# A fused attention and feed-forward layer: weight casts paced by feed-forward progress, 52 direct weight tiles, fuller last-LayerNorm slots

**Profile.** The page is one execution under the profiler, slowest core; times in us unless marked ns, Lnnn a source line. Parts: engine busy times, 40 slices in busy tenths (PEclk is TensorE's granted clock), DMA queues, the critical chain, the costliest instruction groups (busy, mean ns, idle before and its releaser), DMA issues.

```text
span 3657.1 us, 57112 instructions; the slowest of 8 cores (3643.3 to 3657.1 us)
## 1 busy us (share of the span) xinstructions
PE 3338.5 (91%) x19492; PEld 1588.4 (43%) x19800; DVE 2533.2 (69%) x2870; ACT 1900.3 (52%) x2298; POOL 140.9 (4%) x272
## 2 busy tenths in 40 slices
PE   5777778889998998999999998999999999999996
PEld 4555533334443443444444433444444444444442
DVE  6888867668887789888888779888888532221002
ACT  6888845456664555666665554666655322222100
POOL 1111100000001100000000100000000000000000
PEclk9898889999999999999999999999999999999998
DMA  9999998884479874444446994444443465445444
GB/s 116 114 115 116 114 161 167 166 167 139 139 171 208 138 158 147 146 136 139 141 134 158 218 241 147 145 140 139 136 136 124 141 190 182 155 150 155 149 146 138
DMA packets 161036, 550.74 MB, mean 151 GB/s; under 512 B 17208, under 2 KB 17232, under 8 KB 160624
## 3 DMA queue, kind: packets, MB, share of 16 engines
q1 hardware_dynamic: 122256, 415.37, 36.8%
q0 software_dynamic: 38496, 131.70, 27.9%
HBM read 619.40 MB, written 125.83 MB: 204 GB/s over the span
## 4 chain that ended last, share of the span: by engine, by line
PE 62%; DMA 27%; DVE 5%; issue 3%; ACT 1%; POOL 0%; DVEq 0%; SPq 0%; ACTq 0%; POOLq 0%
PE fps L430 41%; PE fps L451 15%; DMA wc<-wgH 13%; DMA w_sb<-wc 6%; DMA w_sb<-wdH 4%; DMA wc<-w_sb 4%; PE cps L495 2%; DVE es_sb L803 2%; PE sps L549 1%; PE qps L526 1%; ACT es_sb L711 1%; DVE zs_sb L784 1%; DVE zs_sb L781 1%; PE qps L538 1%; PE qps L532 1%
## 5 line engine op out<-in xcount | busy, mean ns | idle before, releaser
L430 PE MATMUL fps<-xn_sb,w_sb 128*128 128x512 bf16 x7989 | 1817.1, 383 | 71.0 <-DMA w_sb<-wc 57.0
L430 PEld LDWEIGHTS fps<-xn_sb,w_sb 128*128 128x128 bf16 x8192 | 788.5, 99 | 1044.6 <-issue 148.9
L451 PE MATMUL fps<-gated_sb,w_sb 128*128 128x512 bf16 x3992 | 909.5, 381 | 31.0 <-DMA w_sb<-wdH 23.5
L711 ACT ACTIVATE es_sb<-es_sb 128x4096 bf16<-128x4096 bf16 x238 | 858.0, 3605 | 0.5 <-DVE es_sb L773 0.4
L451 PEld LDWEIGHTS fps<-gated_sb,w_sb 128*128 128x128 bf16 x4096 | 391.6, 98 | 513.6 <-issue 66.1
L773 DVE TENSOR_TENSOR es_sb<-q_sb,kd_sb 128x4096 bf16<-128x4096 bf16 x238 | 543.6, 2285 | 45.7 <-PE cps L495 41.6
L803 DVE TENSOR_TENSOR es_sb<-es_sb,u_sb 128x4096 bf16<-128x4096 bf16 x238 | 545.5, 2292 | 25.5 <-DVE u_sb L799 0.9
L590 ACT ACTIVATE e_sb<-fps 128x512 f32<-128x512 f32 x256 | 152.3, 595 | 759.0 <-PE fps L430 758.6
L814 DVE TENSOR_TENSOR m_sb<-m_sb,fps 128x512 bf16<-128x512 bf16 x256 | 175.1, 684 | 426.7 <-ACT m_sb L604 426.6
L784 DVE TENSOR_TENSOR zs_sb<-zs_sb 128x1024 bf16<-128x1024 bf16 x558 | 262.1, 470 | 58.7 <-DVE zs_sb L781 0.5
L495 PE MATMUL cps<-es_sb,wout_sb 128*64 128x512 bf16 x1164 | 184.6, 414 | 116.7 <-DVE es_sb L803 85.8
(11 more groups left out here) (72 smaller groups left out, 1909.3 us busy)
## 6 DMA issues: line engine op xcount, KB each, us to landing
w_sb<-wc SPq DMA_DIRECT2D x663, 512.0 KB, 3.6
w_sb<-wdH POOLq DMA_DIRECT2D x104, 512.0 KB, 11.2
wc<-w_sb SPq DMA_DIRECT2D x65, 512.0 KB, 11.2
wc<-wgH POOLq DMA_DIRECT2D x64, 512.0 KB, 20.3
wc<-wuH POOLq DMA_DIRECT2D x63, 512.0 KB, 20.3
yT<-gated_sb SPq DMA_DIRECT2D x16, 1024.0 KB, 7.0
xs_sb<-xH POOLq DMA_DIRECT2D x32, 256.0 KB, 8.2
x2w<-xs_sb SPq DMA_DIRECT2D x32, 256.0 KB, 4.8
```

Source lines behind the costliest of these rows:

```text
L430: mm = t.matmul(out=fps[(i + 2) % 4].ap(), lhsT=w_sb[n % RING].ap()[:, ft * 128:(ft + 1) * 128], rhs=xn2_sb[w % 2].ap()[:, ft * W:(ft + 1) ...
L451: mm = t.matmul(out=fps[2 + dt % 2].ap(), lhsT=w_sb[n % RING].ap()[:, sh * 128:(sh + 1) * 128], rhs=gated[:, h * W:(h + 1) * W], start=(h ...
L711: a.activation(out=es, in_=es, func=AF.Exp, scale=0.125).then_inc(sem["exp_done"], 1)
```

**Starting point.**

| quantity | value |
|---|---|
| device time, median of 3 runs | 3662.63 us (3659.53 to 4154.52) |
| time of the profiled execution | 3658.62 us |
| its span on the slowest core | 3657.1 us |
| TensorE busy | 3338.5 us (91%) |
| VectorE busy | 2533.2 us (69%) |
| ScalarE busy | 1900.3 us (52%) |
| GpSimd queue's share of the 16 DMA engines | 27.9% (131.70 MB) |
| SyncE queue's share of the 16 DMA engines | 36.8% (415.37 MB) |
| TensorE waiting for `w_sb<-wc` at line 430 | 57.0 us |
| TensorE waiting for `w_sb<-wdH` at line 451 | 23.5 us |

**Task.**

```python
def attn(x, Wqkv, bqkv, Wout, bout):          # per token: 32 heads attend to each other
    qkv = einsum('nlck,cki->nlci', x.reshape(N, L, 32, 64), Wqkv) + bqkv
    q, k, v = split(qkv, 3)
    attn = softmax(einsum('nlcd,nled->nldce', q, k) / 8)   # one 32 x 32 map for each d
    ctx = einsum('nldcm,nlcd->nldm', attn, v).transpose(0, 1, 3, 2)
    return einsum('nlck,ko->nlco', ctx, Wout) + bout
def ffn(x, w_gate, w_up, w_down):             # 2048 -> 8192 -> 2048
    return (silu(x @ w_gate.T) * (x @ w_up.T)) @ w_down.T
x = x + layernorm(attn(layernorm(x)))
x = x + layernorm(ffn(layernorm(x)))
```

**Patch.** Casts 0 to 88 are issued as before, as soon as the fourth one before has landed. Each later one first waits for a count of finished feed-forward tiles: one cast for each 2.4 tiles. All 192 tiles are cast: up to tile 139 in the first block, from tile 140 in the second. Tiles 140 to 191 are read directly in the first block; no ring buffer is stored any more, and from the second block on every tile comes from `wc`. Slots 2 to 6 of each block hold 22 tiles in place of 16 or 17, the other gate and up slots fewer. The loads of x take another place in GpSimd's queue.

```diff
+FINISH_TILES = 22
+FINISH_IN = {2: (0,), 3: (1, 2), 4: (3, 4), 5: (5, 6), 6: (7,)}
-PRECAST = 127
-UNSTORED = 40
+PRECAST = 140
+LEAD = 88
 def first_group(m):
-    if m <= GU_SLOTS:
-        return m * GU // GU_SLOTS
-    return GU + (m - GU_SLOTS) * (GRP - GU) // (WSLOTS - GU_SLOTS)
+    if m > GU_SLOTS:
+        return GU + (m - GU_SLOTS) * (GRP - GU) // (WSLOTS - GU_SLOTS)
+    heavy = sum(q in FINISH_IN for q in range(m))
+    share = GU - FINISH_TILES
+    plain = GU_SLOTS - len(FINISH_IN)
+    return heavy * FINISH_TILES // len(FINISH_IN) + (m - heavy) * share // plain
 def direct(w, i):
-    return i >= PRECAST if w == 0 else w == 1 and i >= GRP - UNSTORED
-def stored(w, i):
-    return direct(w, i) and (w == 1 or i < GRP - UNSTORED)
+    return w == 0 and i >= PRECAST
+def paced(n):
+    if n < PRECAST:
+        return 12 * (n - LEAD) // 5
+    return GRP + 2 + 12 * (n - PRECAST) // 5
+def slot_of(n):
+    w, i = divmod(n, GRP)
+    return G0 + WSLOTS * w + max(m for m in range(WSLOTS) if first_group(m) <= i)
 def pool_order():
     order = []
     for s in range(XR, NS):
-        order.append((8 * s - 22, "x", s))
-    for n in range(PRECAST):
-        order.append((n / 1.1 - 10 if n < 90 else G0 + 2 + (n - 90) / 1.6, "cast", n))
-    for g in range(G0, G0 + 2 * WSLOTS):
-        for _, w, i in groups_of(g):
-            if direct(w, i):
-                order.append((g - 1, "direct", GRP * w + i))
+        order.append((8 * s - 20, "x", s))
+    for n in range(GRP):
+        order.append((min(n / 1.1 - 7, G0) if n <= LEAD else slot_of(max(1, paced(n))), "cast", n))
+    for i in range(PRECAST, GRP):
+        order.append((slot_of(i - RING) + 0.5, "direct", i))
     return [(kind, n) for _, kind, n in sorted(order)]
 # GpSimd's queue
                     b = n % RING
                     p.wait_ge(sem["ffn_mm"], n - RING + 1)
-                    if store_count(n):
-                        p.wait_ge(sem[f"w_out{b}"], 16 * store_count(n))
                     p.dma_start(out=w_sb[b].ap(), in_=w_source(n % GRP)).then_inc(sem[f"w_cast{b}"], 16)
                     continue
                 b = n % CAST_SEMS
+                if n > LEAD:
+                    p.wait_ge(sem["ffn_mm"], max(1, paced(n)))
                 if n >= CAST_SEMS:
                     p.wait_ge(sem[f"cast{b}"], 16 * (n // CAST_SEMS))
 # SyncE's queue
-                if store_count(n):
-                    s.wait_ge(sem[f"w_out{b}"], 16 * store_count(n))
-                if w == 0:
+                if w == (0 if i < PRECAST else 1):
                     s.wait_ge(sem[f"cast{i % CAST_SEMS}"], 16 * (i // CAST_SEMS + 1))
-                elif w == 1 and stored(0, i):
-                    s.wait_ge(sem[f"w_out{i % RING}"], 16 * (store_count(i) + 1))
-                elif w == 2 and stored(1, i):
-                    s.wait_ge(sem[f"w_out{(GRP + i) % RING}"], 16 * (store_count(GRP + i) + 1))
-            def store_w(n):
-                b = n % RING
-                i = n % GRP
-                s.wait_ge(sem[f"w_cast{b}"], 16 * casts_into(n))
-                s.dma_start(out=wc[i * 128:(i + 1) * 128, :], in_=w_sb[b].ap()
-                            ).then_inc(sem[f"w_out{b}"], 16)
```

More of the change, by code:

```diff
@@ L46 @@
 G2 = (G1 + 3) // 4 * 4
-FINISH_IN = {2: (0,), 3: (1, 2), 4: (3, 4), 5: (5, 6), 6: (7,)}
-PRECAST = 127
-UNSTORED = 40
+PRECAST = 140
+LEAD = 88
 def window_slot(g):
@@ L147, in arrival @@
     return f"w_in{b}", 16 * (n // RING + 1 - casts_into(n))
-def store_count(n):
-    return sum(stored(*divmod(t, GRP)) for t in range(n % RING, n, RING))
 def pool_order():
@@ L158, in pool_order @@
     for s in range(XR, NS):
-        order.append((8 * s - 22, "x", s))
-    for n in range(PRECAST):
-        order.append((n / 1.1 - 10 if n < 90 else G0 + 2 + (n - 90) / 1.6, "cast", n))
-    for g in range(G0, G0 + 2 * WSLOTS):
-        for _, w, i in groups_of(g):
-            if direct(w, i):
-                order.append((g - 1, "direct", GRP * w + i))
-    casts = max(t for t, kind, _ in order if kind == "cast")
-    loads = min(t for t, kind, _ in order if kind == "direct")
-    assert casts <= loads, (casts, loads)
+        order.append((8 * s - 20, "x", s))
[3 more added lines that the diff above has]
+        order.append((slot_of(i - RING) + 0.5, "direct", i))
     return [(kind, n) for _, kind, n in sorted(order)]
@@ L274, in build_program @@
         sem[f"w_cast{i}"] = nc.alloc_semaphore(f"w_cast{i}")
-        sem[f"w_out{i}"] = nc.alloc_semaphore(f"w_out{i}")
     for i in range(CAST_SEMS):
@@ L325, in _ @@
             for b in range(CAST_SEMS):
-                p.wait_ge(sem[f"cast{b}"], 16 * len(range(b, PRECAST, CAST_SEMS)))
+                p.wait_ge(sem[f"cast{b}"], 16 * len(range(b, GRP, CAST_SEMS)))
             for b in range(XR):
@@ L393, in _ @@
                         load_w(n)
-                    if n >= 3 and stored(*divmod(n - 3, GRP)):
-                        store_w(n - 3)
                     if ww >= 1 and i == RING - 1:
@@ L405, in _ @@
                 s.wait_ge(sem[f"w_in{b}"], 16 * (last // RING + 1 - casts_into(last)))
-                s.wait_ge(sem[f"w_out{b}"], 16 * store_count(GRP * NW + (b - GRP * NW) % RING))
             for b in range(XR):
```

**Estimate beforehand.** From the first block's start to about 820 us DMA, not TensorE, was taken to set the end. Terms of 75 - 35 + 28 + 14 = 82 us saved gave 3580 us, range 3540 to 3635 us.

**Effect.** Change in run time: -3.1%.

The kernel after took 3553.5 us (median of 5 runs) against 3663.56 us beside it: a ratio of 0.9692, 95% interval 0.9675 to 0.971, or about 110 us less.

What follows compares the result with a forecast made beforehand.

Steps and rivals of the forecast that it cites:

- The casts ahead of the tile loads: First block's start to about 820 us: four casts in flight stand before each load, costing TensorE about 75 us.
- the count of matmuls: First block's start: TensorE runs 371 matmuls where an unhindered stretch runs 487, 22 us lost in one 91.4 us slice.
- What the casts cost in stretches that had none before: First block's tiles 71 to 125 lose about 15 us, the second block under its casts about 20 us.
- the comparison of 3.9 us of DMA a tile with 3.75 us of TensorE: Paced stretches: 1.9 + 2.0 us of DMA a tile against TensorE's time beside attention, so DMA barely ahead or behind.
- The 4.5 us a cast: GpSimd's queue: 46.8% of 340 us for 34 casts and two loads of x, as all engines' time per cast.
- The other side that the forecast named: Casts over 122 tiles of two blocks saturate DMA, direct loads queue behind x loads: near 3670 us; no separate chance.
- Direct tiles without stores: Direct tiles in both blocks: stores fill DMA, 440 matmuls in place of 487; without stores about 28 us saved.
- Fuller LayerNorm slots: Two block boundaries: fuller slots cover TensorE's waits for VectorE, 7 us at each, 14 us in the sum.

**Why the prediction was right, and which term was mis-sized.**

The forecast was 3580 us, 82 us saved; 3553.5 us came, 110 us saved. The direction held, and the time lies inside the range of 3540 to 3635 us. Its terms, one by one:

**The casts ahead of the tile loads were the main cost: right.** The forecast put 75 us of loss on the first block's start, where casts run beside the loads, and these 71 tiles took 357 us before and 282 after. The pacing put alone into the kernel before made it 70 us faster (ratio 0.9809); taken out of the kernel after it cost 165 to 180 us (3724 us), since there both blocks have casts. **The main cause of the gain: casts that came four in flight, closely one after another, now come about one at a time, so a tile load lands after 5.5 us in place of 15.9, and TensorE no longer waits for it (0 us in place of 53.8, from 500 to 820 us).** The forecast took 25 to 36 us for a load, from two loads on the chain of waits; the median of the 66 loads from 480 to 820 us was 17.9 us. Its 75 us came from the count of matmuls instead, and so wasn't spoiled by it.

TensorE's waits from 500 to 820 us (us in total, times, longest), in the kernel before:

```profile
PE fps L430 <- DMA w_sb<-wc: 53.8, 30, 3.3
```

with four casts in flight in both blocks, with a burst of four for each 9.6 tiles, with one cast for 1.8 tiles, and with two in flight:

```profile
PE fps L413 <- DMA w_sb<-wc: 53.0, 31, 3.3
PE fps L417 <- DMA w_sb<-wc: 12.1, 8, 3.2
PE fps L415 <- DMA w_sb<-wc: 13.7, 12, 3.0
PE fps L415 <- DMA w_sb<-wc: 30.6, 20, 2.8
```

The kernel after and the one with one cast in flight have no such wait there. The table sets these beside how the casts came; the last column is the whole kernel's time, from several chips:

| casts from 89 on | one cast each, leaving out the queue's waits for a free x buffer | load lands after | TensorE's wait for `w_sb` | matmuls (weight loads) | whole kernel |
|---|---|---|---|---|---|
| one for 2.4 tiles (kernel after) | 9.4 us | 5.5 us | 0 | 1750 | 3553.5 us |
| one in flight | 8.6 us | 6.0 us | 0 | 1751 | 3546 us |
| four at once for 9.6 tiles | 10.0 us on average | 11.6 us | 12.1 us | 1675 | 3565 to 3587 us |
| one for 1.8 tiles | 7.6 us | 14.6 us | 13.7 us | 1646 | 3580 to 3585 us |
| two in flight | 6.8 us | 17.2 us | 30.6 us | 1528 | 3662 us |
| four in flight | 5.6 us | 18.3 us | 53.0 us | 1391 | 3724 us |
| four in flight, casts in the first block only (kernel before) | 6.4 us | 15.9 us | 53.8 us | 1368 | 3663.6 us |

TensorE takes a tile in 4.0 us here (282 us for 71), and a load takes about 2.0 us of all DMA engines, so loads need about half of DMA's time. A cast takes 3.1 us in the kernel after, where it waits for a count of finished tiles (33.6% of 320 us for 18.09 MB at 0.524 MB a tile) and 4.1 us with four in flight (45.8% of 320 us for 18.58 MB). At one each 9.4 us casts leave two thirds to the loads. At one each 6.4 us they leave about a third, which makes some 5.6 us a tile while casts run. A load is issued when its buffer's last tile is done, and with five buffers four tiles of 4.0 us then stand between, 16 us. Loads that land after 5.5 or 6.0 us on the median never make TensorE wait; medians of 14.6 to 18.3 us, near or above these 16, do, and in bursts, with a median of 11.6 us, some loads still come too late. The granted clock fell with the waits, 0.94 on average over this stretch before, 1.00 after.

That only the mean number of casts for each tile counts is refuted: with one for 1.8 tiles more casts came for each load (42 for 76 loads) than with two in flight (35 for 70) or in the kernel before (31 for 62), and TensorE waited 13.7 us against 30.6 and 53.8. That any backlog is as bad is refuted too: in bursts of four at the paced mean rate TensorE waited 12.1 us. How many are in flight and how closely casts follow one another changed together in most of these runs, so their shares are not told apart.

The Trainium skill's page "DMA: Bandwidth & Descriptors", section "Queues, rings and completion order", says that each DMA engine takes turns, packet by packet, between the queue rows that have work. By that rule a second cast in flight would hurt by keeping GpSimd's row from running empty; the traces agree in outcome (landing after 6.0 and 17.2 us), but they don't show the turns, so this reason is argued and not shown.

**What the casts cost in stretches that had none before: the mis-sized term.** The forecast put 35 us on it, 15 for the rest of the first block's gate and up tiles and 20 for the second block. It came to nothing. With the old slots put back, so that these stretches differ from the kernel before by their casts, tiles 71 to 127 took 227 us on every core, as in the kernel before, and the second block's first 160 tiles took 664 us (664 to 666 before). A second trace, from another chip, has 227 to 230 and 664 to 672 us. The failed step is the comparison of 3.9 us of DMA a tile with 3.75 us of TensorE, and both numbers were off. The 4.5 us a cast were read from a stretch where four were in flight; paced, a cast takes 3.1 us (3.3 in a second trace of the same kernel), and a tile then needs 1.3 + 2.0 = 3.3 us of DMA. The 3.75 us stand in no row: TensorE takes 4.0 us a tile, in these very tiles before the change too (227 us for 57), so that even 3.9 us of DMA would have cost nothing. The price of a cast was taken from the very state that the change ends. The other side that the forecast named, DMA saturated at 4.3 us a tile and 3670 us in all, fails by the same numbers.

**Direct tiles without stores: right.** 28 us forecast, 13 and 17 us in the two traces. Two other runs bear it out: with the pacing alone the kernel took 3584 us, with everything but the fuller slots 3557 us, 27 us less, though on another chip. In the second block two things changed at once, the store that is gone and a bf16 load in place of a second float32 read; no run parts them.

**Fuller LayerNorm slots: right in mechanism, one boundary of two.** 14 us forecast, 7 at each of two block boundaries. The wait for VectorE's attention product, 10.6 and 11.3 us before, was nearly gone at both. The third block took 773 us in place of 783, so 10 us came at its boundary, net of a new wait of 4.3 us for VectorE's gated product. At the second block's boundary nothing came: there the new wait was 4.9 us, and one load landed only after 23.7 us, beside stores of the output (`yT`), a store of x and casts, a wait of 8.3 us that the forecast did not have. With one cast in flight in place of the count that wait was 0.3 us and the second block 10 us shorter. The other slots, which now hold fewer tiles, cost some us too: tiles 64 to 127 of the second block took 258 us in place of 254.

The forecast's terms against what the tiles show: 75 for the casts at the first block's start against 75, -35 against 0, 28 against 30, 14 against 10; the first tile came 5 us later and the slots cost 1 or 2 us elsewhere, which makes the 109 us between the two traces. The miss of 28 us is the bad term of 35 us less these small ones. On another chip the gain was nearer 90 us (3649 us before, 3556.0, 3559.5 and 3605.0 us after): the kernel before ran 14 us faster there. The new place of the loads of x in GpSimd's queue was not tried alone.

**What to carry to other kernels.**

Give a background transfer that shares the DMA engines with a critical load a pace tied to the consumer's progress, or a depth of one; the total or mean rate may stay the same, but its rate while it runs must leave the critical load its share. Here the depth of one was the simpler edit and at least as fast (3546 us). Look at the critical load's time to landing against the consumer's time for a ring less one buffer (here 16 us), not at the mean DMA share (0.87 before, 0.85 after, in the same 320 us). And don't price a transfer from a saturated stretch when the change is to end the saturation; a later stretch without the transfer (227 us for 57 tiles here) gives the consumer's own time to hold against it.

**What was not expected of the hardware.**

- The same cast takes more DMA time the more are in flight: 3.1 to 3.3 us of 16 engines when paced, 3.5 us with one in flight and no count (41.8% of 320 us for 20.27 MB), 3.9 us with two in flight (45.6% of 320 us for 19.75 MB), 4.1 us with four. It isn't the mean rate: bursts of four at the paced mean rate took about 4.0 us a cast (41.3% of 320 us for 17.53 MB). A few loads of x are counted in.
- One cast in flight instead of two let DMA move more: 200 against 182 GB/s at the same share of 0.91, and the casts through it were no fewer.
- The 457 us of casts at the head of the chain before did not set when the first block starts. After the change, with casts 0 to 88 issued as before, the chain there holds attention work instead, and the first feed-forward matmul starts at 484.6 us, against 480.6 us before. A chain that passes through a queue which is merely always busy can show its work and not a bound.
